# A tower kernel on one core: another order of the operations on all engines

### What does this kernel compute?

```python
h = tok_ref(x, ...)            # emb[tokens] + position; q, k, v; softmax; wo; layer norm; relu(h1 @ w1) @ w2; layer norm
# attention, added to h
Q = jnp.einsum('bnd,hzd->bhnz', x, Wqr); K = jnp.einsum('bnd,hzd->bhnz', x, Wkr)
F1 = jnp.einsum('hzd,bhkz->bkhd', Wqr, K); F2 = jnp.einsum('hzd,bhqz->bqhd', Wkr, Q)
attn = softmax(einsum('bhqz,bhkz->bhqk', Q, K) * betas)
T1 = jnp.einsum('bkhd,bhqk->bqd', F1, attn); T2 = jnp.einsum('bqhd,bhqk->bkd', F2, attn)
h = h + (T1 + T2)
# experts, added to h
probs = softmax(flat @ router_w.T); topk_probs, topk_idx = top_k(probs, 2)
balanced = topk_probs / running[topk_idx]; balanced = balanced / balanced.sum(-1)
outs = einsum('tei,ehi->teh', silu(einsum('th,eih->tei', flat, w1)), w2)
h = h + (outs at topk_idx, weighted by balanced)
```

### What was edited?

The order of operations in the tower's bodies changes on TensorE, ScalarE, VectorE and GpSimd, the skews are renumbered by one except on GpSimd, and the PSUM banks of the tower are assigned anew. The waits follow: some move to another operation, some semaphores go, three come (`hida_ready`, `kb2_hi_ready`, `slotf_ready`). The operations themselves and the part of the experts stay as they are. The diff, cut:

```diff
--- before.py
+++ after.py
         SB = [ps[:, 5, :], ps[:, 6, :], ps[:, 3, 0:2 * P], ps[:, 4, 0:2 * P]]
         SB_AB = ps[:, 5:7:1, :]
         SB_CD = ps[:, 3:5:1, 0:2 * P]
-        XT = ps[:, 0, 0:2 * P]
+        XT = ps[:, 4, 0:2 * P]
         QA = ps[:, 1, 0:2 * P]
         KB = ps[:, 0, 0:P + D]
-        PT0 = ps[:, 0, :]
-        PT1 = ps[:, 7, :]
-        PT2 = ps[:, 2, :]
-        OO = ps[:, 3, 0:2 * P]
-        YY = ps[:, 4, 0:D]
-        H1T = ps[:, 2, 0:2 * P]
-        FA = ps[:, 4, 0:3 * P]
-        FB = ps[:, 7, 0:3 * P]
-        ZZ = ps[:, 3, 0:D]
+        PT0 = ps[:, 5, :]
+        PT1 = ps[:, 6, :]
+        PT2 = ps[:, 7, :]
+        OO = ps[:, 7, 0:2 * P]
+        YY = ps[:, 3, 0:D]
+        H1T = ps[:, 0, 0:2 * P]
+        FA = ps[:, 3, 0:3 * P]
+        FB = ps[:, 4, 0:3 * P]
+        ZZ = ps[:, 4, 0:D]
         XNT = ps[:, 0, 0:2 * P]
-        QA2 = ps[:, 3, 0:2 * P]
-        KB2 = ps[:, 4, 0:P]
-        TOK = ps[:, 3, 0:3 * P]
-        P2T0 = ps[:, 1, :]
-        P2T1 = ps[:, 7, :]
-        P2T2 = ps[:, 3, :]
+        QA2 = ps[:, 0, 0:2 * P]
+        KB2 = ps[:, 3, 0:P]
+        TOK = ps[:, 2, 0:3 * P]
+        P2T0 = ps[:, 7, :]
+        P2T1 = ps[:, 1, :]
+        P2T2 = ps[:, 7, :]
         AA = ps[:, 1, 0:NG * P]
-        UU = ps[:, 7, 0:D]
-        X2T = ps[:, 7, 0:2 * P]
+        UU = ps[:, 2, 0:D]
+        X2T = ps[:, 4, 0:2 * P]
         LG = ps[:, 2, 0:E]
-        RANK = ps[:, 2, 0:E]
...
             def body(i):
                 if i > 0:
                     at(i, 0, gather)
-                at(i, 9, ids)
-                at(i, 9, sc1)
-                at(i, 6, norq2a)
-                at(i, 6, norq2b)
-                at(i, 7, eps3)
-                at(i, 5, eps2)
-                at(i, 7, pow3)
-                at(i, 5, pow2)
+                at(i, 4, h1b)
                 if i > 1:
                     at(i, 1, embed)
+                at(i, 3, pow0)
+                at(i, 5, spr20)
+                at(i, 8, ids)
+                at(i, 4, pow1)
                 at(i, 9, sc0)
-                at(i, 1, res)
-                at(i, 3, pow0)
-                at(i, 4, pow1)
-                at(i, 5, spr20)
                 at(i, 2, norm2a)
                 at(i, 2, norm2b)
-                at(i, 3, h1b)
+                at(i, 5, norq2a)
+                at(i, 5, norq2b)
+                at(i, 1, res)
+                at(i, 4, eps2)
+                at(i, 6, eps3)
+                at(i, 4, pow2)
+                at(i, 6, pow3)
+                at(i, 8, sc1)
...
             def xT(t):
                 pe_.wait_ge(x_ready, t + 1)
-                if t > 0:
-                    pe_.wait_ge(v_ready, t)
+                if t > 2:
+                    pe_.wait_ge(z_ready, t - 2)
                 transposed_pair(XT, x).then_inc(xT_ps, 1)
 
             def qkv_full(t):
                 pe_.wait_ge(xT_ready, t + 1)
-                if t > 0:
...
             def pT0(t):
-                pe_.wait_ge(xT_ready, min(t + 2, T))
                 transposed_heads(PT0, prob, 0).then_inc(pT0_ps, 1)
 
             def pT1(t):
+                pe_.wait_ge(p2_ready, t + 1)
                 pe_.wait_ge(pn01_ready, t + 1)
-                if t > 3:
-                    pe_.wait_ge(p2T1_ready, t - 3)
                 transposed_heads(PT1, prob, 1).then_inc(pT1_ps, 1)
 
             def pT2(t):
                 pe_.wait_ge(pn2b_ready, t + 1)
-                if t > 0:
-                    pe_.wait_ge(h1T_ready, t)
                 if t > 4:
                     pe_.wait_ge(filled_ready, t - 4)
                 transposed_heads(PT2, prob, 2).then_inc(pT2_ps, 1)
 
             def o(t):
                 pe_.wait_ge(pT2_ready, t + 1)
-                if t > 2:
-                    pe_.wait_ge(padb_ready, t - 2)
                 for pairs in ((0, 1, 2, 3), (4, 5, 4, 5)):
                     for j in range(2):
                         for n, m in enumerate(pairs):
...
             def s2(t):
-                pe_.wait_ge(p2_ready, min(t + 4, T))
-                pe_.wait_ge(qk2a_ready, t + 1)
+                pe_.wait_ge(pT0_ready, min(t + 4, T))
                 pe_.wait_ge(kb2_lo_ready, t + 1)
+                pe_.wait_ge(kb2_hi_ready, t + 1)
                 band_scores(SB, qk2a[:, 0, :], qk2a[:, 1, :], kb2_lo, kb2_hi).then_inc(s2_ps, 1)
 
             def p2T0(t):
+                pe_.wait_ge(p2T2_ready, t + 1)
+                transposed_heads(P2T0, prob2, 0).then_inc(p2T0_ps, 1)
+
+            def p2T1(t):
                 pe_.wait_ge(p0_ready, min(t + 5, T))
-                transposed_heads(P2T0, prob2, 0).then_inc(p2T0_ps, 1)
-
-            def p2T1(t):
                 pe_.wait_ge(qn01_ready, t + 1)
                 transposed_heads(P2T1, prob2, 1).then_inc(p2T1_ps, 1)
 
             def p2T2(t):
                 pe_.wait_ge(oT_ready, min(t + 4, T))
-                pe_.wait_ge(qn2b_ready, t + 1)
-                pe_.wait_ge(padb_ready, t + 1)
                 transposed_heads(P2T2, prob2, 2).then_inc(p2T2_ps, 1)
...
             def body(i):
-                if i == 2:
+                if i == 1:
                     pe_.wait_ge(late_in, 16 * len(LATE))
-                at(i, 5, qk2_rest)
-                if i > 1:
-                    at(i, 1, xT)
-                at(i, 2, pT1)
-                at(i, 6, a)
-                at(i, 5, s2)
-                at(i, 2, pT0)
-                at(i, 3, h1T)
-                at(i, 6, u)
-                at(i, 7, rank)
-                at(i, 1, qkv_full)
-                at(i, 2, pT2)
-                at(i, 5, tok)
-                at(i, 3, ff1_full)
-                at(i, 1, qkv_rest)
-                at(i, 3, ff1_rest)
-                at(i, 2, o)
-                at(i, 1, s)
-                at(i, 5, p2T2)
-                at(i, 6, x2nT)
-                at(i, 4, xnT)
-                at(i, 2, yy)
-                at(i, 3, ff2)
+                if i > 0:
+                    at(i, 0, xT)
                 at(i, 6, lg)
-                at(i, 5, p2T1)
-                at(i, 4, qk2_full)
-                at(i, 5, p2T0)
+                at(i, 1, pT1)
+                at(i, 1, pT0)
+                at(i, 5, a)
+                at(i, 4, s2)
+                at(i, 2, h1T)
+                at(i, 6, rank)
+                at(i, 5, u)
+                at(i, 0, qkv_full)
+                at(i, 1, pT2)
+                at(i, 4, tok)
+                at(i, 2, ff1_full)
+                at(i, 0, qkv_rest)
+                at(i, 2, ff1_rest)
+                at(i, 1, o)
+                at(i, 0, s)
+                at(i, 3, xnT)
+                at(i, 5, x2nT)
+                at(i, 4, p2T2)
+                at(i, 1, yy)
+                at(i, 2, ff2)
+                at(i, 3, qk2_full)
+                at(i, 4, p2T1)
+                at(i, 4, p2T0)
+                at(i, 3, qk2_rest)
...
             def exp0(t):
+                act.wait_ge(nm0_ready, t + 1)
                 exponentials(0, SA, prob, nmax, lsum).then_inc(p0_ready, 1)
 
             def exp1(t):
-                act.wait_ge(nm0_ready, t + 1)
                 exponentials(1, SA, prob, nmax, lsum).then_inc(p1_ready, 1)
...
             def exq0(t):
+                exponentials(0, SB, prob2, nmax2, lsum2).then_inc(q0_ready, 1)
+
+            def exq1(t):
                 act.wait_ge(n20_ready, t + 1)
-                exponentials(0, SB, prob2, nmax2, lsum2)
-
-            def exq1(t):
-                exponentials(1, SB, prob2, nmax2, lsum2).then_inc(q1_ready, 1)
+                exponentials(1, SB, prob2, nmax2, lsum2)
...
             def body(i):
-                if i == 2:
+                if i == 1:
                     act.wait_ge(late_in, 16 * len(LATE))
-                at(i, 1, cxT)
-                at(i, 7, lgexp)
-                at(i, 2, cpT1)
-                at(i, 6, ca)
-                at(i, 2, cpT0)
-                at(i, 3, ch1T)
-                at(i, 5, exq2)
-                at(i, 5, exq0)
-                at(i, 2, cpT2)
-                at(i, 5, exq1)
-                at(i, 3, hida)
-                at(i, 2, co)
-                at(i, 3, hidb)
                 at(i, 5, cp2T2)
-                at(i, 6, cx2nT)
-                at(i, 4, cxnT)
+                at(i, 1, exp0)
                 at(i, 1, exp1)
-                at(i, 1, exp0)
+                at(i, 1, exp2)
                 at(i, 5, cp2T1)
                 at(i, 5, cp2T0)
-                at(i, 1, exp2)
+                at(i, 0, cxT)
+                at(i, 1, cpT1)
+                at(i, 1, cpT0)
+                at(i, 6, lgexp)
+                at(i, 5, ca)
+                at(i, 2, ch1T)
+                at(i, 4, exq2)
+                at(i, 1, cpT2)
+                at(i, 4, exq1)
+                at(i, 4, exq0)
+                at(i, 2, hidb)
+                at(i, 1, co)
+                at(i, 2, hida)
+                at(i, 3, cxnT)
+                at(i, 5, cx2nT)
...
             def rec01(t):
```

(192 more changed lines are left out.)

### Where does the old version spend its time?

How to read it: one execution, slowest core, us unless ns; L and a number is a source line. 1 busy time by engine, 2 the same in 40 slices (tenths; PEclk the granted TensorE clock), 3 DMA queues, 4 the chain that set the end, 5 groups by cost and what they waited for, 6 DMA issues and landing times.

```text
span 1660.4 us, 51752 instructions
## 1 busy us (share of the span) xinstructions
PE 1595.7 (96%) x17594; PEld 1446.4 (87%) x17594; DVE 1313.6 (79%) x4649; ACT 1120.2 (67%) x4627; POOL 1008.2 (61%) x1441
## 2 busy tenths in 40 slices
PE   4899999999999999999999999999769999999997
PEld 3788898898988888889898888888659999999997
DVE  3689999999899989989999998998755655666564
ACT  3688888888888888888888888888512222222221
POOL 3456666666666666666666666665425666666665
PEclk9999999999999999999999999999969999999999
DMA  3031200100100110010010010000023444444443
GB/s 93 9 131 57 65 23 22 29 24 21 29 24 22 26 27 22 21 29 24 21 29 24 21 26 26 21 24 22 21 67 65 66 68 68 67 67 66 63 68 39
DMA packets 63817, 67.92 MB, mean 41 GB/s; under 512 B 9857, under 2 KB 59522, under 8 KB 63362
## 3 DMA queue, kind: packets, MB, share of 16 engines
q0 software_dynamic: 28800, 32.85, 12.5%
q1 hardware_dynamic: 34242, 32.05, 6.7%
q10 hardware_dynamic: 576, 0.41, 0.1%
HBM read 30.02 MB, written 35.27 MB: 39 GB/s over the span
## 4 chain that ended last, share of the span: by engine, by line
PE 92%; DMA 2%; ACT 2%; DVE 1%; issue 1%; POOL 1%; SPq 1%; POOLq 0%; DVEq 0%
PE ps L689 11%; PE ps L931 10%; PE ps L676 8%; PE ps L758 7%; PE ps L911 7%; PE ps L739 5%; PE ps L918 4%; PE ps L718 4%; PE ps L825 4%; PE ps L812 3%; PE ps L817 3%; PE ps L749 2%; PE ps L644 2%; PE ps L645 2%; PE ps L666 2%; PE ps L776 1%
## 5 line engine op out<-in xcount | busy, mean ns | idle before, releaser
L972 ACT ACTIVATE prob<-ps,nmax 128x128 f32<-128x128 f32 x1536 | 546.8, 403 | 15.8 <-DVE nmax L1173 15.8
L972 ACT ACTIVATION_READ_ACCUMULATOR prob<-ps,nmax 128x1 f32 x1536 | 374.4, 244 | 0.0
L689 PE MATMUL ps<-id_sb,prob 128*128 128x128 f32 x1536 | 242.9, 282 | 15.2 <-DVE prob L1184 10.9
L626 POOL DMA_INDIRECT out<-prob,dest x136 | 228.0, 1676 | 45.8 <-issue 24.3
L1173 DVE TENSOR_REDUCE nmax<-ps 128x8 f32<-128x1024 f32 (+1 forms) x256 | 232.2, 948 | 25.5 <-PE ps L676 25.1
L1100 ACT ACTIVATE prob<-ps 128x512 f32<-128x512 f32 x102 | 60.8, 596 | 277.3 <-PE ps L918 277.3
L689 PEld LDWEIGHTS ps<-id_sb,prob 128*128 128x128 f32 x1536 | 180.7, 146 | 58.9 <-issue 44.4
L514 POOL TENSOR_TENSOR sd<-mv,half_sb 128x1 f32<-128x1 f32 x64 | 36.2, 566 | 226.7 <-DVE mv L1209 226.7
L963 ACT ACTIVATE prob2T<-ps 128x512 f32<-128x512 f32 x192 | 114.9, 598 | 70.0 <-PE ps L689 70.0
L963 ACT ACTIVATE probT<-ps 128x512 f32<-128x512 f32 x192 | 117.7, 614 | 58.2 <-PE ps L689 58.2
L1184 DVE TENSOR_TENSOR prob<-prob,rsum 128x1024 f32<-128x1024 f32 x128 | 155.8, 1217 | 0.1
(11 more groups left out here) (240 smaller groups left out, 4775.3 us busy)
## 6 DMA issues: line engine op xcount, KB each, us to landing
xr<-regions SPq DMA_DIRECT2D x136, 100.5 KB, 2.5
out<-h_ring SPq DMA_DIRECT2D x64, 96.0 KB
m_sb<-in_m SPq DMA_DIRECT2D x2, 3072.0 KB, 16.4
out<-prob,dest POOLq DMA_INDIRECT x136, 3.8
regions<-xs,slot POOLq DMA_INDIRECT x128, 2.7
w_sb<-in_w SPq DMA_DIRECT2D x2, 576.0 KB
xg<-in_emb,idx_sb POOLq DMA_INDIRECT x64, 3.8
regions<-zero_rows SPq DMA_DIRECT2D x1, 804.0 KB, 6.1
```

Source lines behind the costliest of these rows:

```text
L626: pool.indirect_dma_start(out, bass.IndirectOffsetOnAxis(ap=dest[n][:, 0:1], axis=0), yo[:, n % 4, :], None, compute_op=ALU.add).then_inc( ...
L689: mm = pe_.transpose(dst[:, n * P:(n + 1) * P], src[:, 4 * part + n, :], id_sb[:])
L972: e = act.activation(dst[:, h, :], bank[:, n * P:(n + 1) * P], ACT.Exp, bias=nm[:, h:h + 1], accum_out=ls[:, h:h + 1])
```

### How long did it take before?

| what | value |
|---|---|
| median of three runs | 1662.93 us (1662.18 to 1668.36) |
| profiled execution, its own time | 1662.24 us |
| span of the profiled execution | 1660.4 us |
| PE busy | 1595.7 us, 96% |
| DVE, ACT, POOL busy | 79%, 67%, 61% |
| chain that ended last, on PE | 92% |
| mean granted TensorE clock | 0.987 |

### What was expected?

The prediction took the length of TensorE's own instruction stream, only permuted by the change, to bound the tower. Sum: 1663 + 0 (stream) + 0 (ends) + 2 (waits) = 1665 us, range 1652 to 1688.

### Faster or slower?

Change in run time: +0.29%.

| | before | after |
|---|---|---|
| median of 20 runs | 1666.44 us | 1669.95 us |
| lowest and highest | 1660.09, 1669.51 | 1666.19, 1674.33 |
| ratio after / before | | 1.0029, 95% interval 1.0019 to 1.0040 |
| profiled execution, its span | 1660.4 us | 1667.4 us |
| busy, PE, DVE, ACT, POOL | 96%, 79%, 67%, 61% | 96%, 77%, 68%, 56% |

A forecast was written before the change was run, and what follows sets the result against it.

The forecast's parts named there:

- The steady rate is TensorE's own stream, and its permutation is free: In the tower, TensorE's instruction stream sets the rate, 18.03 us per tile; the change only permutes it, counted as 0.
- A slack becomes a wait of a tenth of a microsecond or less per tile: At the second score product, waiting for PT0's copy, slack 0.3 us to none; 0.1 us per tile costs 6, 2 counted.
- ScalarE waits for the transposes of the last four heads ahead of eight exponentials, and about 0.6 us of slack remain: After the second maxima, ScalarE must wait for PT2's transposes, near 616, before eight exponentials; about 0.6 us estimated to remain.
- The ends count 0: Filling and draining of the tower, depth in bodies staying seven: 0 with a few us either way.

### Why the forecast of a small loss held, and which of its steps did not

The forecast was 1665 us from a base of 1663 (the median of three runs), so 2 us more, with 1652 to 1688 as range. Measured over 20 runs each were 1669.95 us against 1666.44, and 0.29% (4.8 us) by the ratio of the runs: within half a per cent, on the slower side. Most of the distance from 1665 to 1669.95 is the base, which lay 3.5 us under the median of 20 runs. The main cause of the loss that the runs show is a wait of TensorE for one result of VectorE, 46 ns in each tile and some 2.6 us in all; about 2 us of the 4.8 have no shown cause.

- *The steady rate is TensorE's own stream, and its permutation is free.* Right. With VectorE's reciprocal of the second attention's sums moved behind the op `x2n`, and nothing else, a tile of the new order takes 18.027 us, as in the kernel before.
- *A slack becomes a wait of a tenth of a microsecond or less per tile.* Right in kind, wrong in place. The forecast named the second score product, which now waits for the copy of the first four heads' transposed probabilities, and found a slack of 0.3 us down to none there. In the trace after, ScalarE has made that copy by 614.89 us and the product starts at 615.58, so 0.7 us were left; between the start of the products ahead of it and its own start lie 1.448 us in both kernels, so it does not wait. The chain up to the copy was sized right, 6.6 us from the first of ScalarE's twelve exponentials (6.5 to 6.8 forecast), but in the new order the product starts 7.3 us behind that exponential and not 6.7. The wait that cost time is another: that of the router's transposes for `xs`, the normalised rows that VectorE writes in `x2n`. The new order puts them 0.29 us after the first transpose behind the scores and puts VectorE's writing of `xs` behind three other operations and not ahead of them. From `xs` complete to `xs` read were 1.2 us; now it is 0.15 us, which is also what it takes in the last tile, where TensorE idles 2.48 us for `xs`. So no slack is left, and a tile takes 46 ns more, some 2.6 us in all. With the reciprocal moved and `xs` earlier these 46 ns are gone, and the ratio falls from 1.0029 to 1.0013 (0.9999 to 1.0028). The forecast had put in 2 us for a wait that does not exist; that they come near the 2.6 us of the real one is luck.
- *ScalarE waits for the transposes of the last four heads ahead of eight exponentials, and about 0.6 us of slack remain.* It does wait there, 0.67 us in the trace after, but no wait of TensorE followed from it, as the 18.027 us without the wait for `xs` show.
- *The ends count 0.* Too simple, though its sum is near. In VectorE's new order the last casts of slot numbers stand later: the third last behind the last attention result, the second last behind the last rank. Each cast waits for the scatters of the tile before it, 4.7 to 5.0 us from cast to cast, so the last one comes 5.6 us after the last rank product (3.5 and 3.7 us in two traces before), and the experts start 18.2 us after it (15.2 and 15.9). Against this the way from the last tile's QKV product to its rank is 79.7 us (82.3 and 83.8). Both together are 97.9 us, and 97.5 and 99.7 before, so no net loss of the ends shows. Moving only the last casts and scatters forward gave 3.0 us, ratio 1.0011 (0.9995 to 1.0027), and 95.6 us for both stretches: it shows what the chain of casts costs, and not that the change lost all of it.
- *What stays open.* Some 2 us of the loss. The two traces, before and after, differ by 7.0 us: 2.6 in the filling (up to the 9th tile), 2.5 in the tiles from there to the last, 0.4 in the two stretches just named, 1.6 behind the start of the last up product of the experts, where VectorE once waits 2.6 us for a scatter of results and 1.1 before, and -0.1 in the rest. The filling and the end also differ from execution to execution. Two executions of the kernel before started their 9th tile at 145.6 and 148.7 us, with mean granted clocks of 0.94 and 0.80 over the first 60 us; the kernel after started it at 148.2 with 0.88, and its five variants at 147.9 to 152.2. The end took 18.7 and 18.8 us before, and 18.9 to 20.3 in the six traces of the new order. The share of the order in that cannot be told from the clock's and from chance. The page "TensorE: Matmul & The Clock Gate" of the Trainium skill (Part 1) says that the number of cold matmuls of one kernel varies from run to run; the two traces of one kernel agree, with 7 and 27 us at the low level of 1.2 GHz in the filling.

With the wait for `xs` and the longer chain of casts both taken out by order alone, the reciprocal behind `x2n` and the last casts and scatters early, the kernel took 1663.84 us, ratio 0.9992 (0.9977 to 1.0007): the loss is gone. In part that is a gain which the kernel before did not have, as it takes 93.9 us from the last tile's QKV product to the experts' start (97.5 and 99.7 before). Each of the two moves alone changes the time by less than the intervals can tell (0.16% and 0.18%, each give or take about 0.18%); both together, 0.37%, are clear of them.

### What carries over to other kernels?

In a loop that one engine fills, compare start-to-start distances of the same operation pair by pair, and the period to the nanosecond: a wait shorter than the overlap of two matmuls shows as no idle time, yet it is paid once per tile. Look at the single periods too: one tile of 18.61 us among 47 of 18.027 gives the same mean as a price of 12 ns per tile. When a search moves a consumer forward, look at when each of its operands is complete against its new place; here one 0.2 us operation moved behind the producer bought back the whole steady loss. Look at the drain on its own: an operation whose place is harmless in the loop can wait there for the slowest engine of the last tile, with everything that follows the loop behind it.

### What was not expected of the hardware?

- Runs of the kernel before spread from 1659.15 to 1669.11 us, twice the effect under study, and faster runs have a higher mean granted clock (0.990 in the run of 1659.91 us, 0.979 in one of 1667.65 us). The period per tile was 18.0266 us in both of its traces. For 46 ns per tile the period was the better instrument.
- An unchanged loop of the experts ran at 24.27 us per pass, and at 24.60 to 24.65 us in ten passes of the kernel with two slot buffers, whose code differs ahead of the loop alone. Its second pass took 24.26 us in both traces before and 25.81 us after. Why was not found.
- From the end of the VectorE operation that writes `xs` to the start of the TensorE transpose that waits for it lie 0.15 us, in the loop of the kernel after and in the last tile of both kernels. A gap of that size between a writer and its reader is a wait and no slack.
